# Values of the second cross attention by rounded products from split weights, with a product of zeros behind each chunk of the maxima stage

## What was changed

The weights of keys and values lie in one tile, `low_rows`. Before, only the three key parts were split into a rounded high part and a low part; now the whole tile is (512 columns in place of 384, on ScalarE and GpSimd). A chunk of values becomes three rounded products, high by low, low by high and high by high, in place of two in full F32. In the maxima stage a product of zeros (full F32, 128x128) goes into bank 2 behind each chunk but the first. The tile of the penalties, `pen_s`, now lies in `heads1`.

```diff
--- before.py
+++ after.py
@@ -180,8 +180,6 @@
         hmask4, hmask6, causal = in_full["hmask4"], in_full["hmask6"], in_full["causal"]
         v_pick, v_pick2 = (in_full[n].rearrange("p (r d) -> p r d", r=2) for n in ("v_pick", "v_pick2"))
         q_w = in_full["q_w"].rearrange("p (e d) -> p e d", e=2)
-        v_w = low_rows[0:ONE + 1, 0:D]
-        k_w = low_rows[0:CA, D:4 * D].rearrange("p (e d) -> p e d", e=3)
         m1, m2 = sb("m1", [D, FF]), sb("m2", [D, FB, D])
 
         qT = sb("qT", [128, PAIRS, 128])
@@ -194,10 +192,12 @@
         heads1 = sb("heads1", [128, H, DH1])
         hmax, den = sb("hmax", [128, H]), sb("den", [128, H])
         mask_s, mask_k = sb("mask_s", [128, S], U8), sb("mask_k", [KPAD, B, NC], U8)
-        pen_s, pen_r = sb("pen_s", [128, S]), sb("pen_r", [128, S], F32R)
+        pen_s, pen_r = heads1[:, 0:S // DH1, :].rearrange("p h d -> p (h d)"), sb("pen_r", [128, S], F32R)
         ident_r = sb("ident_r", [128, 128], F32R)
 
-        k_wr = sb("k_wr", [CA, 2, 3, D], F32R)
+        low_r = sb("low_r", [CA, 2, 4 * D], F32R)
+        k_wr = low_r[:, :, D:4 * D].rearrange("p t (e d) -> p t e d", e=3)
+        v_wr = low_r[0:ONE + 1, :, 0:D]
         ctxa = [sb(f"ctxa{b}", [128, NC, CA]) for b in range(B)]
         c_hi = [sb(f"c_hi{b}", [CA, T], F32R) for b in range(B)]
         c_lo = [sb(f"c_lo{b}", [C, T], F32R) for b in range(B)]
@@ -1214,6 +1214,8 @@
                     values_chunk_pe(pe, 4, (k - 1,))
                 else:
                     values_chunk_pe(pe, 5, (k - 5,))
+                if k > 0:
+                    keep_clock_pe(pe, 2, 1)
             first_shift1_pe(pe, 0, slice(0, 2))
             pe.wait_ge(*upto("vals.done", 2 * NB - 1))
             keep_clock_pe(pe, 3, FIRST_CLOCK)
@@ -1223,11 +1225,11 @@
 
         def keys_weights_act(act):
             act.wait_ge(*upto("layer1_in", LAYER1))
-            act.copy(k_wr[:, 0, :, :], k_w[:, :, :]).then_inc(sem("keys.w_hi"), 1)
+            act.copy(low_r[:, 0, :], low_rows[0:CA, :]).then_inc(sem("keys.w_hi"), 1)
 
         def keys_weights_pool(pool):
             pool.wait_ge(*upto("keys.w_hi", 1))
-            pool.tensor_tensor(k_wr[:, 1, :, :], k_w[:, :, :], k_wr[:, 0, :, :].bitcast(F32), ALU.subtract
+            pool.tensor_tensor(low_r[:, 1, :], low_rows[0:CA, :], low_r[:, 0, :].bitcast(F32), ALU.subtract
                                ).then_inc(sem("keys.w_lo"), 1)
 
         def key_block(i):
@@ -1264,8 +1266,9 @@
             for j in chunks:
                 keys = slice((PB * k + j) * KP, (PB * k + j + 1) * KP)
                 dst = ps[0:KP, VALUE_BANKS[i], j * D:(j + 1) * D]
-                pe.matmul(dst, c_hi[b][0:ONE + 1, keys].bitcast(F32), v_w[:, :], start=True, stop=False)
-                mm = pe.matmul(dst, c_lo[b][:, keys].bitcast(F32), v_w[0:C, :], start=False, stop=True)
+                pe.matmul(dst, c_hi[b][0:ONE + 1, keys], v_wr[:, 1, :], start=True, stop=False)
+                pe.matmul(dst, c_lo[b][:, keys], v_wr[0:C, 0, :], start=False, stop=False)
+                mm = pe.matmul(dst, c_hi[b][0:ONE + 1, keys], v_wr[:, 0, :], start=False, stop=True)
             if chunks[-1] == PB - 1:
                 mm.then_inc(sem("vals.T"), 1)
 
```

## What the kernel has to compute

```
# layer 1, cross attention
h = _layernorm(x, ln2_w, ln2_b)
q = (h @ q_w + q_b).reshape(B, T, H, HD).transpose(0, 2, 1, 3)
k = (enc @ k_w + k_b).reshape(B, S, H, HD).transpose(0, 2, 1, 3)
v = (enc @ v_w + v_b).reshape(B, S, H, HD).transpose(0, 2, 1, 3)     # enc: 1500 x 96, v_w: 96 x 128
attn = jnp.einsum('bhtd,bhsd->bhts', q, k) * scale
attn = jnp.where(enc_mask[:, None, None, :], neg, attn)
attn = jax.nn.softmax(attn, axis=-1)
ca = jnp.einsum('bhts,bhsd->bhtd', attn, v).transpose(0, 2, 1, 3).reshape(B, T, C)
x = x + ca @ out_w + out_b
```

## Where the time went without the edit

| what | value |
| --- | --- |
| time, median of 3 (lowest to highest) | 202.97 us (202.96 to 203.19) |
| the profiled execution, whose own time is given as its span, on the slowest core | 201.5 us |
| spans of the 8 cores | 200.0 to 201.5 us |
| TensorE (PE) busy | 186.1 us, 92% |
| VectorE (DVE) / ScalarE (ACT) / GpSimd (POOL) busy | 113.8 / 113.4 / 60.2 us |
| mean granted TensorE clock, every core | 1.000 |
| chain that ended last | PE 80%, DVE 11%, ACT 4% |

### One profiled run, no edit

How to read it: one execution, slowest core, us unless ns; L and a number is a source line. 1 busy time by engine, 2 the same in 40 slices (tenths; PEclk the granted TensorE clock), 3 DMA queues, 4 the chain that set the end, 5 groups by cost and what they waited for, 6 DMA issues and landing times.

```text
span 201.5 us, 4101 instructions; the slowest of 8 cores (200.0 to 201.5 us)
## 1 busy us (share of the span) xinstructions
PE 186.1 (92%) x1690; PEld 152.0 (75%) x1690; DVE 113.8 (56%) x217; ACT 113.4 (56%) x190; POOL 60.2 (30%) x78
## 2 busy tenths in 40 slices
PE   0898979899999999999999999999999999998994
PEld 0785968678788888988887799688666677776794
DVE  4149676877876747564123244735897994750141
ACT  2146366488678788577896466442322546565522
POOL 7701065984513423322356054121500000000010
PEclk9999999999999999999999999999999999999999
DMA  6999970000000000000000000000000000000000
GB/s 106 296 324 329 243 279 0 7 0 2 0 0 3 0 0 0 3 0 0 0 0 5 0 0 0 3 0 0 5 0 0 3 3 0 3 3 3 3 0 13
DMA packets 3602, 8.25 MB, mean 41 GB/s; under 512 B 800, under 2 KB 1312, under 8 KB 3584
## 3 DMA queue, kind: packets, MB, share of 16 engines
q1 hardware_dynamic: 3440, 7.93, 13.4%
q10 hardware_dynamic: 144, 0.07, 0.1%
HBM read 7.92 MB, written 0.07 MB: 40 GB/s over the span
## 4 chain that ended last, share of the span: by engine, by line
PE 80%; DVE 11%; ACT 4%; issue 2%; DMA 1%; POOL 1%; DVEq 0%; POOLq 0%
PE ps L1196 6%; PE ps L1067 5%; PE ps L613 5%; PE ps L620 5%; PE ps L671 5%; PE ps L614 5%; PE ps L673 5%; PE ps L672 5%; PE ps L678 4%; PE ps L532 3%; PE ps L355 3%; PE ps L1267 3%; DVE pmax L552 3%; PE ps L1268 2%; PE ps L297 2%
## 5 line engine op out<-in xcount | busy, mean ns | idle before, releaser
L651 POOL TENSOR_TENSOR p_lo<-pT,p_hi 125x448 fp32r<-125x448 f32 x20 | 23.8, 1190 | 40.9 <-ACT p_hi L647 40.9
L628 ACT ACTIVATE pT<-ps 125x448 f32<-125x448 f32 x48 | 26.1, 544 | 13.6 <-PE ps L620 12.6
L640 ACT ACTIVATE pT<-ps 125x2016 f32<-125x2016 f32 (+1 forms) x11 | 18.7, 1698 | 17.5 <-PE ps L1196 17.5
L647 ACT CAST p_hi<-pT 125x448 fp32r<-125x448 f32 x48 | 27.2, 568 | 1.4
L559 DVE TENSOR_REDUCE pmax<-ps 128x1 f32<-128x500 f32 x30 | 19.9, 676 | 11.7 <-PE ps L532 11.7
L651 DVE TENSOR_TENSOR p_lo<-pT,p_hi 125x448 fp32r<-125x448 f32 x28 | 18.4, 658 | 12.3 <-ACT p_hi L647 11.9
L324 POOL TENSOR_TENSOR rstd<-var,neg_half 128x1 f32<-128x1 f32 x6 | 3.3, 556 | 72.0 <-DVE var L306 72.0
L1101 DVE TENSOR_REDUCE pmax<-ps 112x1 f32<-112x500 f32 x30 | 18.6, 673 | 4.7 <-PE ps L1067 4.6
L613 PE MATMUL ps<-q_lo,c_hi 96*125 96x448 f32 x48 | 18.2, 380 | 0.0
L671 PE MATMUL ps<-p_hi,cv_hi 125*97 125x448 f32 x48 | 17.7, 369 | 0.1
L620 PE MATMUL ps<-q_hi,c_hi 97*125 97x448 f32 x48 | 17.7, 369 | 0.0
(11 more groups left out here) (192 smaller groups left out, 365.0 us busy)
## 6 DMA issues: line engine op xcount, KB each, us to landing
ctxa<-in_ctx SPq DMA_DIRECT2D x2, 594.0 KB, 10.4
full<-in_full SPq DMA_DIRECT2D x1, 535.0 KB, 13.0
sa_wq<-in_sa_wq SPq DMA_DIRECT2D x2, 256.0 KB, 3.7
sa_wk<-in_sa_wk SPq DMA_DIRECT2D x1, 512.0 KB, 7.0
sa_wv<-in_sa_wv SPq DMA_DIRECT2D x1, 512.0 KB, 7.5
sa_wo<-in_sa_wo SPq DMA_DIRECT2D x1, 512.0 KB, 9.4
ca_wq<-in_ca_wq SPq DMA_DIRECT2D x1, 512.0 KB, 12.6
ca_wo<-in_ca_wo SPq DMA_DIRECT2D x1, 512.0 KB, 15.4
```

Source lines behind the costliest of these rows:

```text
L628: act.activation(pT[g % DEPTH], ps[0:KP, 2 + g % 3, 0:HS], ACT.Exp, scale=scale).then_inc(sem(n + ".p"), 1)
L647: act.copy(p_hi[g % DEPTH][:, :], pT[g % DEPTH][:, :]).then_inc(sem("ca0.ph"), 1)
L651: eng.tensor_tensor(p_lo[g % DEPTH][:, :], pT[g % DEPTH][:, :], p_hi[g % DEPTH][:, :].bitcast(F32), ALU.subtract).then_inc(sem("ca0" + sig ...
```

## Measured

Change in run time: +4.1%.

| what | before | after |
| --- | --- | --- |
| time on the device, median | 202.97 us (202.85 to 203.43, 5 runs) | 211.44 us (211.07 to 225.79, 5 runs) |
| ratio to before, 95% interval | | 1.0408 (1.0392 to 1.0425) |
| profiled execution: slowest span | 201.5 us | 209.7 us (211.44 us on the device) |
| spans of the eight cores | 200.0 to 201.5 us | 201.4 and 201.7 us on two cores, 208.6 to 209.7 us on six |
| mean granted TensorE clock | 1.000 on all | 1.000 on those two, 0.950 or 0.951 on the six |

What follows compares the result with a forecast made beforehand. The prediction took TensorE to bound most of the kernel, with VectorE's reductions running without a gap in the maxima stage. Its terms, -0.35 -0.3 -0.2 -0.4 +0.2 = -1.05 us, gave 201.9 us, range 201.1 to 202.8.

Steps and rivals of the forecast that it cites:

- The clock: TensorE's granted clock, full throughout in the profile before; the forecast sum holds no term for a fall.
- strongest counter-case: TensorE, idle over a microsecond in the norms, falls to 1.2 GHz; three maxima-stage pairs take 2 us each: 204.5 us; slower 0.10.
- The rounded products' price: Chunks of values: three rounded products should take 0.20 to 0.35 us a chunk, against 0.44 us before.
- the change between kinds: Switches between kinds of products on TensorE: if dearer, they would merely eat the gain; no separate chance given.
- The gain at the norms: Shorter fillers in layer-norm waits: 0.3 and 0.35 us at two norms, 0.2 at the next, 0.4 before the first reduction.
- The product of zeros in the maxima stage: Behind chunks in the maxima stage: 0.22 us on TensorE, said to fit into what shorter chunks leave.
- GpSimd's longer split: GpSimd's split of the weights takes 0.34 us longer, its first low part comes later; TensorE waits 0.2 us.

## Looking back

### Why the prediction was wrong

**Main cause.** The change made TensorE's work around the fourth layer norm (ln4) so thin, with shorter chunks and 0.68 us idle in one piece, that its granted clock fell from 2.4 to 1.2 GHz on six of eight cores, and stayed there for 20.5 us, through all but the start of the maxima stage, in which VectorE reduces pairs of score blocks to maxima. Nine pairs of products follow each other there, each with a chunk of values behind it and all but the first with a product of zeros. Once the clock had fallen, a pair came every 2.05 us instead of every 1.12 us; the stretch from VectorE's first reduction to the second time it adds negated maxima to the queries (the second shift, L1155) took 20.69 us where the clock fell, and 12.38 us where it held in the same execution. With three products of zeros put into TensorE's idle time ahead of ln4's transposition, and nothing else changed, all eight cores kept the clock and the kernel took 203.19 us in place of 211.44. With only the seven chunks around ln4 back in full F32 the clock held on all cores too, and it took 203.45 us; with only those seven rounded, and no products of zeros in the maxima stage, seven cores fell and it took 210.87.

**The clock: the step that failed.** The prediction's sum put the clock's cost at nothing. It named the fall as its strongest counter-case, since the shorter chunks no longer cover the norms' waits, but gave "slower" one chance in ten, and let the fall cost only three pairs, 204.5 us. Where it was looked for, at the norms, was right; its chance and its length were not. On five of the six cores it came ahead of the second of the nine pairs, on the sixth behind the second, it lasted to the end of the stage, and the time was 211.44 us. The thinning could have been read ahead of the run: six chunks lie in the 4 us around the norm, 0.11 us less each are 0.66 us, and TensorE was busy there for 3.82; the profile after shows 3.32 busy, with 0.68 us idle in one piece (0.18 before). That this is thin enough for the fall, no row of the kernel before shows. The price of a fall through the whole stage could be read too: the pair's work on TensorE, 1.05 us, doubled is 2.1 us against VectorE's 1.12, about 1 us more for each pair that a fall reaches.

The Trainium skill, page "TensorE: Matmul & The Clock Gate", section "What's actually happening", says that the throttled state is the default and that activity releases it, and that there are two levels. The traces agree on the levels: every stretch of the changed kernel's profile stands at 1.00 or 0.50, or holds a change between them. On the release they show a limit: on core 0 TensorE was recorded as busy 4.00 of 4.00 us in each stretch from 144 to 160 us, and the clock stayed at 0.50, so being recorded as busy didn't release it there.

**The rounded products' price: right.** Forecast 0.20 to 0.35 us a chunk; measured three records at 0.11 us, 0.33 us. What the sum left out is the change between kinds, which stood only among the rivals, as something that would eat the gain. The first full product behind rounded ones takes about 0.1 us more: the two query products behind the third norm (ln3) start 0.32 us apart, not 0.23. In the maxima stage a pair, a chunk and a product of zeros take 0.40, 0.38 and 0.37 us, and the last is 0.22 us among its like.

**The gain at the norms: right in kind, too large.** Forecast 0.3 us from ln2's norm, 0.35 from ln3's, 0.6 from ln4's to the first reduction. Measured on cores with the full clock: 0.12, 0.22 and 0.27 us. At ln3 the transposition of the normalised rows did come 0.14 us earlier and the queries another 0.15 us, as forecast; then the change of kinds took 0.09 us back. At ln4 the queries came 0.21 us earlier, as forecast, but the chunk ahead of the first pair shrank from 0.63 to 0.48 us only, and 0.10 us went to the slower start of the queries.

**The product of zeros in the maxima stage: wrong.** It was said to fit into what the shorter chunks leave. The pair's work became 1.16 us on TensorE (8.09 us over seven pairs, on a core with the full clock) against VectorE's 1.12. At the forecast's own upper price of a chunk, 0.35 us, it couldn't fit: 1.05 less 0.09 and plus 0.22 is 1.18 us. VectorE still reached its eighth reduction without a gap (7.92 us behind the first, against 7.91), but TensorE was late at the end, and with it the products (L1142) that the first shift waits for: the stretch grew by 0.57 us. Without the last product of zeros it was 0.35 us. Yet the products are needed: with the wait at ln4 filled but none of them in the stage, all cores fell inside the stage and the kernel took 205.95 us.

**GpSimd's longer split: right, sized low.** Forecast 0.2 us; the kernel before with the split lengthened (and the penalties' tile moved, as in the change) took 203.26 us (ratio 1.0020), and the stretch behind the split grew from 90.09 to 90.42 us. The split took 0.29 us longer, GpSimd's next low part of the probabilities began 0.29 us later behind the split's start (3.99 us in place of 3.70), and TensorE's pause ahead of the products that follow it grew by 0.2 us.

**The sum.** With the clock held, the parts are +0.31 -0.12 -0.22 -0.27 +0.57, 0.27 us, and the changed kernel with the filled wait measured 0.22 us over the kernel before, which its interval (0.9997 to 1.0022) doesn't tell from none. So without the fall, too, the time, 203.19 us, would have been outside the forecast's 201.1 to 202.8 us. The 1.3 us between this sum and the forecast's 1.05 us of gain are smaller gains at the norms (0.6 us), the maxima stage (0.6 us) and a larger price of the split (0.1 us).

**What stays open.** Full F32 chunks with the same idle time weren't tried, so what part of the thinness at ln4 is the idle time and what part the kind of product isn't separated; only that filling the idle time is enough. The three products that filled it are in full F32, so a filling of rounded ones isn't tested either.

### What to carry to other kernels

Work that fills a wait of TensorE may be carrying its clock: before you shorten it, add up what TensorE will be idle there, and what the next ten to twenty microseconds would cost at half the clock, which here was 8.3 us for a gain of 0.6. If the filling work gets cheaper, put products of zeros into the wait that opens (it cost nothing measurable here). Where TensorE is within some hundredths of a microsecond of setting the pace, each one costs time, and in the maxima stage they were needed all the same. Count a change between rounded and full products as about 0.1 us, and don't interleave them one by one.

### What the runs showed of the hardware

- Three rounded products of 128 columns cost 0.33 us, 0.11 us each; a full F32 product of the same size is recorded as two of 0.11 us. So three rounded products in place of two full ones save a quarter, not more. A rounded product of 500 columns took 0.23 us, and 128/500 of that would be 0.06 us, so the price of 0.11 us isn't in proportion to the columns.
- The fall isn't the same on all cores of one execution: two of eight kept the clock with the same program and the same idle time ahead of ln4's transposition (0.68 us on core 0, which fell, and on core 2, which didn't). In the other executions of the changed kernel one core kept it, or none.
- Low clock didn't end when TensorE was recorded as wholly busy; on core 0 it lasted from 140.9 to 161.4 us, just past the twelve recorded products of zeros behind the first shift. It lasted 20.5 us on each of the six cores. In the kernel that fell inside the stage (idle time at ln4 filled, no products of zeros in the stage) it lasted 10.2 us on four cores and 13.7 us on the other four; on core 2 it fell at 145.9 us and was back at 156.1 us.
